# The second performer of an image tower: strided planes and half-height taps in place of gathered patches

**Profiler page.** How to read it: one execution, slowest core, us unless ns; L and a number is a source line. 1 busy time by engine, 2 the same in 40 slices (tenths; PEclk the granted TensorE clock), 3 DMA queues, 4 the chain that set the end, 5 groups by cost and what they waited for, 6 DMA issues and landing times.

```text
span 1294.1 us, 24170 instructions
## 1 busy us (share of the span) xinstructions
PE 1096.5 (85%) x7632; PEld 853.3 (66%) x7632; DVE 926.5 (72%) x4060; ACT 644.0 (50%) x1605; POOL 456.1 (35%) x411
## 2 busy tenths in 40 slices
PE   2699999999885995899999656799989898989975
PEld 1467777776663663666666335688878888888864
DVE  2266666766666975788888523779999898989972
ACT  0235444445334884565655335446655565556421
POOL 1113444324426761121122421234534444454422
PEclk9999999999886996999999686789999999999987
DMA  5322222220000000000000010000000000000000
GB/s 149 98 69 72 67 79 68 69 66 2 1 1 1 1 1 1 1 1 0 0 0 1 31 46 1 1 4 3 5 5 3 5 3 5 3 5 3 7 7 6
DMA packets 20853, 28.69 MB, mean 22 GB/s; under 512 B 3759, under 2 KB 20208, under 8 KB 20786
## 3 DMA queue, kind: packets, MB, share of 16 engines
q1 hardware_dynamic: 19114, 25.07, 6.7%
q10 hardware_dynamic: 1672, 2.77, 0.8%
HBM read 26.01 MB, written 1.82 MB: 22 GB/s over the span
## 4 chain that ended last, share of the span: by engine, by line
PE 30%; DVE 28%; issue 21%; POOL 8%; ACT 6%; SPq 3%; DMA 2%; ACTq 2%; POOLq 0%; DVEq 0%
DVE work L1033 6%; PE psum L1559 5%; DVE late L1383 4%; PE psum L1555 4%; PE psum L1790 3%; POOL late L563 3%; DVE work L1144 2%; DVE late L1371 2%; DVE late L1303 2%; PE psum L1678 2%; PE psum L1692 2%; DMA late<-in_x 2%; ACT late L661 2%; SPq L413 2%; PE psum L1585 2%
## 5 line engine op out<-in xcount | busy, mean ns | idle before, releaser
L1514 PE MATMUL psum<-a_wcat,work 128*121 128x258 f32 (+1 forms) x640 | 170.6, 404 | 30.4 <-DVE work L1144 30.4
L563 POOL TENSOR_TENSOR late<-late,kmask 96x648 f32<-96x648 f32 x88 | 117.3, 1344 | 156.4 <-ACT late L862 156.1
L1033 DVE SCALAR_TENSOR_TENSOR work<-psum,rstd,work 126x256 f32<-126x256 f32 x256 | 108.8, 479 | 81.1 <-PE psum L1559 81.1
L1514 PEld LDWEIGHTS psum<-a_wcat,work 128*121 128x121 f32 (+1 forms) x640 | 112.1, 189 | 70.6 <-issue 35.7
L1559 PE MATMUL psum<-work,late 128*126 128x256 f32 x512 | 130.7, 399 | 0.0
L692 ACT ACTIVATE work<-work 126x512 f32<-126x512 f32 x64 | 40.6, 634 | 156.0 <-DVE work L1033 156.0
L1559 PEld LDWEIGHTS psum<-work,late 128*126 128x126 f32 x512 | 93.4, 192 | 34.1 <-issue 22.6
L1790 PE MATMUL psum<-late 96*108 96x216 f32 x528 | 105.0, 348 | 0.0
L1790 PEld LDWEIGHTS psum<-late 96*108 96x108 f32 x528 | 90.9, 175 | 4.9
L469 POOL TENSOR_TENSOR y_mem<-work 126x512 f32<-126x512 f32 x32 | 40.6, 1270 | 149.5 <-DVE work L1066 149.5
L431 POOL TENSOR_TENSOR rstd<-var_eps,neg_half 121x2 f32<-121x2 f32 x32 | 22.6, 706 | 186.3 <-DVE var_eps L1123 186.3
(11 more groups left out here) (219 smaller groups left out, 2679.6 us busy)
## 6 DMA issues: line engine op xcount, KB each, us to landing
late<-in_x SPq DMA_DIRECT2D x28, 346.5 KB
late<-in_x SPq DMA_DIRECT2D x28, 220.5 KB
late<-in_x SPq DMA_DIRECT2D x28, 110.2 KB
out<-late SPq DMA_DIRECT2D x22, 81.0 KB
late<-in_x ACTq DMA_DIRECT2D x4, 346.5 KB
late<-in_x ACTq DMA_DIRECT2D x4, 220.5 KB
work<-in_wqkv SPq DMA_DIRECT2D x2, 436.5 KB
y_mem<-in_a_w SPq DMA_DIRECT2D x1, 480.0 KB
```

What stands on the lines that cost most here:

```text
L563: nc.gpsimd.tensor_tensor(fr.kx[:, half, :].rearrange("p (i h t) -> p i h t", i=GI, h=6), keys.broadcast_to([HALF, GI, 6, T3]), kept.broad ...
L1033: last = nc.vector.scalar_tensor_tensor(out=z1[p % 2][0:NT1, 2 * c + i, 0:NW], in0=psum[0:NT1, 2 * i + h, at:at + NW], scalar=rstd1[b % 2] ...
L1514: last = nc.tensor.matmul(psum[0:st.nt, c, 0:columns], patches(st, xbuf[par], c, kk), st.wcat_all[0:rows, kk, 0:columns], start=(kk == 0), ...
```

**Timings so far.**

| | before |
|---|---|
| median of 3 runs | 1297.43 us (1296.57 to 1304.65) |
| the profiled execution, its own time | 1295.99 us |
| its span | 1294.1 us |
| TensorE matmul busy | 1096.5 us (85%) |
| VectorE busy | 926.5 us (72%) |
| ScalarE busy | 644.0 us (50%) |
| GpSimd busy | 456.1 us (35%) |
| mean granted TensorE clock | 0.936 of full speed |

**Task.**

```python
def _performer(x, n1g, n1b, kqvw, ...):
    h = _ln(x, n1g, n1b)
    kqv = h @ kqvw + kqvb
    k, q, v = (kqv[..., :EMB], kqv[..., EMB:2 * EMB], kqv[..., 2 * EMB:])
    kp, qp = (_prm_exp(k, wrand), _prm_exp(q, wrand))
    D = jnp.einsum('btm,bm->bt', qp, jnp.sum(kp, 1))[..., None]
    kptv = jnp.einsum('btd,btm->bdm', v, kp)
    y = jnp.einsum('btm,bdm->btd', qp, kptv) / (D + 1e-08)
    y = v + (y @ projw + projb)
    h2 = _ln(y, n2g, n2b)
    return y + (jax.nn.gelu(h2 @ w1 + b1, approximate=False) @ w2 + b2)

def _forward(x, a1, a2, proj_w, proj_b):
    t = _performer(_unfold(x, 7, 4, 2), *a1)
    ...
    t = _performer(_unfold(t, 3, 2, 1), *a2)
    ...
    return _unfold(t, 3, 2, 1) @ proj_w + proj_b
```

**Patch.** GpSimd copies each unit's maps, both images of a pair at once, into six planes: one for each column tap and for even and odd rows. A tap is then a contiguous run of 121 elements in a plane. TensorE takes nine taps of 64 rows for each image, one image on the lower and one on the upper half of the rows, each with weights that lie on its half (`swapped` holds those whose rows must change halves). Statistics come from the maps: ScalarE squares the maps, TensorE adds maps and squares over the channels into four column groups for four units, VectorE adds the 3 x 3 windows once for a batch of four units, and a transpose turns the result. The reciprocal root is taken for a batch. The output product is cut in two 64-row matmuls. The loops over units are written out rather than looped on the engines.

```diff
+        msq = [two_tile(P, 2, MAP1) for _ in range(2)]
+        planes = [two_tile(P, 2, PLANES) for _ in range(2)]
...
+        def pool_planes(pool, u):
+
+            if u >= 2:
+                pool.wait_ge(*k2("main", 2 * (u - 1)))
+            maps = y1_all[:, 2 * u:2 * u + 2, :].rearrange("p n (r c) -> p n r c", c=PAD1)
+            for kh, rows in ((0, S2 + 1), (1, S2)):
+                for kw in range(3):
+                    at = plane_at(kh, kw)
+                    last = nc.gpsimd.tensor_copy(
+                        planes[u % 2][:, :, at:at + rows * S2].rearrange("p n (r c) -> p n r c", c=S2),
+                        maps[:, :, kh:kh + 2 * rows - 1:2, kw:kw + 2 * S2 - 1:2])
+            last.then_inc(k["taps"], 1)
+
+        def pool_two(pool):
+            for u in range(-1, UNITS2 + 2):
+                if 0 <= u - 2:
+                    pool_back2(pool, u - 2)
+                if 0 < u + 1 < UNITS2:
+                    pool_planes(pool, u + 1)
+                if (u + 1) % 4 == 0 and u + 1 < UNITS2:
+                    pool_rstd2(pool, (u + 1) // 4)
+                if 0 <= u < UNITS2:
+                    pool_residual2(pool, u)
...
             pool.wait_ge(m["out"], two.m0)
+            nc.gpsimd.memset(summap, 0.0)
+            nc.gpsimd.memset(mp, 0.0).then_inc(x_made["set"], 1)
+            pool_planes(pool, 0)
             nc.gpsimd.memset(y2_all, 0.0).then_inc(zeroed, 1)
             pool.wait_ge(zeroed, 3)
-            pool_performer(pool, two)
+            pool_two(pool)
...
-            nc.scalar.activation(xsqbuf, xbuf[par], ACT.Square).then_inc(k["xsq"], 1)
...
+            nc.scalar.activation(msq[u % 2], y1_all[:, 2 * u:2 * u + 2, :], ACT.Square).then_inc(k["xsq"], 1)
...
-            nc.vector.tensor_reduce(
-                tapsum[par][:, 0:NCH * T2].rearrange("p (c t) -> p c t", c=NCH),
-                xsqbuf.rearrange("p (c k t) -> p c t k", c=NCH, k=NTAP), AX_X, ALU.add).then_inc(k["taps"], 1)
...
-            for kk in range(st.nk):
-                rows = krows(st, kk)
-                columns = MEAN + 1
-                last = nc.tensor.matmul(psum[0:st.nt, c, 0:columns], patches(st, xbuf[par], c, kk),
-                                        st.wcat_all[0:rows, kk, 0:columns], start=(kk == 0), stop=(kk == st.nk - 1))
-            nc.tensor.matmul(psum[0:st.nt, c, SQ:SQ + 1], tapsum[par][0:st.kp, st.nt * c:st.nt * c + st.nt],
-                             st.inv[:, 0:1], start=True, stop=True).then_inc(k["main"], 1)
...
+            for g in range(4):
+                src = y1_all[:, 2 * u + g % 2, :] if g >= 2 else msq[u % 2][:, g % 2, :]
+                last = nc.tensor.matmul(psum[32 * g:32 * g + 32, 7, 0:T1], hot[:, 32 * i:32 * i + 32],
+                                        src.rearrange("p (r c) -> p r c", c=PAD1)[:, 1:1 + S1, 1:1 + S1],
+                                        start=(i == 0), stop=(i == 3), skip_group_check=True)
+            last.then_inc(k["streams"], 1)
...
+            taps = [(kk, upper, tap) for kk, pair in enumerate(TAPS) for upper, tap in enumerate(pair)]
+            for n, (kk, upper, tap) in enumerate(taps):
+                at = plane_at(*tap)
+                for i in range(2):
+                    rows = slice(EMB * i, EMB * i + EMB)
+                    weights = two.wcat_all if i == upper else swapped
+                    last = nc.tensor.matmul(psum[0:T2, 2 * h + i, 0:MEAN], planes[u % 2][rows, h, at:at + T2],
+                                            weights[rows, kk, 0:MEAN], start=(n == 0), stop=(n == len(taps) - 1),
+                                            skip_group_check=True)
+            last.then_inc(k["main"], 1)
...
+        def pe_two(pe):
+            pe.wait_ge(x_made["swapped"], 32)
+            for u in range(-AHEAD2, UNITS2 + 2):
+                if u == -1:
+                    pe_main2(pe, 0, 0)
+                if 0 < u < UNITS2:
+                    pe_main2(pe, u, 0)
+                if 0 <= u - 2:
+                    pe_y2(pe, u - 2)
+                if (u + 1) % 4 == 0 and 0 <= u + 1 < UNITS2:
+                    pe_select2(pe, (u + 1) // 4)
+                if 0 <= u < UNITS2:
+                    pe_main2(pe, u, 1)
+                if 0 <= u - 1 < UNITS2:
+                    pe_kvq2(pe, u - 1)
+                if u + AHEAD2 < UNITS2:
+                    pe_streams2(pe, u + AHEAD2)
+                if 0 <= u - 1 < UNITS2:
+                    pe_mp2(pe, u - 1)
```

More of the change, by code:

```diff
@@ L34 @@
 NW = 4 * EMB
+UNITS2, AHEAD2 = B // NCH, 5
+EVEN, ODD = (S2 + 1) * S2, S2 * S2
+PLANES = 3 * (EVEN + ODD)
 NTAP = 5
@@ L181, in build @@
         two_tile = carver(work)
-        xbuf = [two_tile(P, NCH * NTAP * T2) for _ in range(2)]
-        xsqbuf = two_tile(P, NCH * NTAP * T2)
-        tapsum = [two_tile(P, NCH * P) for _ in range(2)]
+        msq = [two_tile(P, 2, MAP1) for _ in range(2)]
+        planes = [two_tile(P, 2, PLANES) for _ in range(2)]
+        summap = two_tile(P, PAD1, PAD1)
+        across = two_tile(P, PAD1, S2)
+        window = two_tile(P, S2, S2)
         z = [two_tile(P, NCH, MEAN) for _ in range(2)]
@@ L190, in build @@
         kv = two_tile(EMB + 1, NCH, M)
-        qT = two_tile(P, NT1)
-        mp = two_tile(P, NCH, EMB + 1)
+        qT = two_tile(P, T2)
+        mp = two_tile(P, 2 * (EMB + 1))
         yn = two_tile(P, NCH, EMB)
+        gel = [two_tile(P, NCH * P) for _ in range(2)]
+        swapped = sb("swapped", [P, NTAP, MEAN])
+        hot = sb("hot", [P, 4 * 32])
+        stat2 = sb("stat2", [P, 4, 8])
+        sqm2 = sb("sqm2", [P, 2, 8])
+        var2 = sb("var2", [P, 2, 8])
+        var_eps2 = sb("var_eps2", [P, 2, 8])
+        rstd2 = [sb(f"rstd2_{i}", [P, 2, 8]) for i in range(2)]
         xd = sb("xd", [P, NCH, 2])
-        stat = sb("stat", [P, NCH, 2])
         sqm = sb("sqm", [P, 2 * NCH])
         var = sb("var", [P, 2 * NCH])
-        var_eps = sb("var_eps", [P, NCH])
-        rstd = sb("rstd", [P, NCH])
         var_eps_m = [sb(f"var_eps_m{i}", [P, 2 * NCH]) for i in range(2)]
@@ L234, in build @@
         slots = late[:, 0:SLOTS * 3 * XW].rearrange("p (n u t) -> p n u t", n=SLOTS, u=3)
-        square_tile = carver(xsqbuf)
+        square_tile = carver(work)
         ysq = [square_tile(P, 2 * NCH, EMB) for _ in range(2)]
@@ L256, in build @@
         for i in range(2):
-            old_input = carver(xbuf[i])
+            old_input = carver(work, 2 * 2 * MAP1 + i * 1536)
             wqkv.append(old_input(HALF + 1, 2, 3 * D))
@@ L402, in _ @@
                 load_pair(sp, p)
[L404 to L408, removed]
+            sp.wait_ge(w["mlp_set"], 2)
+            for lower, taps in ((0, NTAP - 1), (EMB, NTAP)):
+                sp.dma_start(swapped[lower:lower + EMB, 0:taps, :],
+                             two.wcat_all[EMB - lower:P - lower, 0:taps, 0:MEAN]).then_inc(x_made["swapped"], 16)
+            sp.wait_ge(*k2("y", UNITS2))
             sp.dma_start(pw, a["pw"]).then_inc(t_in, 16)
@@ L424, in _ @@
                 sp.wait_ge(res_out[par], 16 * (NG // 2 + 1))
[L427 to L464, removed]
+        def pool_rstd2(pool, b):
+            pool.wait_ge(*k2("var_eps", b + 1))
+            if b >= 2:
+                pool.wait_ge(*k2("z", 2 * 4 * (b - 1)))
+            nc.gpsimd.tensor_tensor(rstd2[b % 2][0:T2, :, :], var_eps2[0:T2, :, :],
+                                    half1[0:T2, 0:16].rearrange("p (a i) -> p a i", a=2), ALU.pow).then_inc(k["rstd"], 1)
@@ new lines, in pool_residual2, with pool_back2 @@
+        def pool_residual2(pool, u):
+            pool.wait_ge(*k2("z", 2 * u + 2))
+            if u >= 2:
+                pool.wait_ge(*k2("y", u - 1))
+            pjb = two.pjb[0:T2, :].unsqueeze(1).broadcast_to([T2, NCH, EMB])
+            nc.gpsimd.tensor_tensor(vb[u % 2][0:T2, :, :], z[u % 2][0:T2, :, V0:V0 + EMB], pjb, ALU.add
+                                    ).then_inc(k["vb"], 1)
+        def pool_back2(pool, u):
+            pool.wait_ge(*k2("yn", u + 1))
+            pool.wait_ge(*k2("vb", u + 1))
+            nc.gpsimd.tensor_tensor(y_out2[0:T2, u, :, :], yn[0:T2, :, :], vb[u % 2][0:T2, :, :], ALU.add
+                                    ).then_inc(k["y"], 1)
@@ L509, in build @@
         KV1, MP1 = 2 * M, 2 * M + 2 * NT1
+        QT2, MP2 = NCH * M, NCH * M + T2
         def per_head(x):
@@ L523, in _ @@
                 nc.gpsimd.memset(st.bias[:, ONE:ONE + 1], 1.0)
+            nc.gpsimd.memset(hot[:, :], 0.0).then_inc(x_made["set"], 1)
+            pool.wait_ge(x_made["set"], 1)
+            for at in range(2):
+                nc.gpsimd.memset(hot[EMB * at:EMB * at + EMB, at:at + 3 * 34 + 1:34], 1.0 / F2)
             nc.gpsimd.memset(scratch[0:1, 0:1], 0.0).then_inc(const_set, 1)
@@ L608, in gather_ops @@
             return last
[L610 to L617, removed]
         def gather_g(copy, it, i):
@@ L635, in act_exp @@
[L635 to L650, removed]
@@ L652, in act_mp, with act_copy, act_square2, act_sums2 @@
```

(207 more changed lines are left out.)

150 lines of the change are left out of this document (34 added, 116 removed).

**Effect.** Run time went down by 5.2%.

The changed kernel takes 1230.22 us (median of 4 runs, 1229.75 to 1232.53), the kernel before 1297.0 us (median of 4 as well): a ratio of 0.9476, 95% interval 0.9439 to 0.9513, 67 us faster. The profiled execution took 1232.53 us, its span is 1230.7 us, with a mean granted clock of 0.931.

A forecast was written before the change was run, and what follows sets the result against it. TensorE was taken to set the second performer's 13.3 us unit. About 1.5 us a unit, 24 us in all, and 8 us at the start gave 1297 - 24 - 8 = 1265 us, range 1248 to 1288.

The forecast's parts named there:

- 24 and 8 us: Second performer: about 1.5 us a unit, 24 us in all, and 8 us gained at its start.
- sums of squares: Second performer, TensorE: the tap-sum matmuls L1516 go, 4.4 / 3 = 1.5 us less a unit.
- streams: Second performer, TensorE: the four column-group streams come back at about 1.0 us a unit.
- attention, with the split output product: Second performer, TensorE: the split output product saves about 0.3 us a unit.
- waits, less those that come new: TensorE's 1 us wait a unit for VectorE goes; 0.6 us allowed for new waits behind scalar copies and batch edges.
- the price of the main product: Second performer, TensorE: 72 half-height records at 0.142 us, as in the first performer, cost 10.2 us a unit instead of 10.5.
- That TensorE sets the stage: Second performer, about 487 to 723 us: TensorE sets the 13.3 us unit, main matmuls taking 10.5 us.
- The start: First main matmul waits from 487.2 to 501.4 us; planes come sooner, statistics and GpSimd's queue delay the second unit: 8 us gained.
- The way to end slower, pairs that do not overlap: Main product: each record costs 0.24 us, main 17.5 us a unit, time about 1390 us; chance of slower 0.06.

**Why the prediction was right in direction and wrong in size.**

Main cause, outright: a unit of the second performer (four images) fell from 13.41 to 10.19 us because TensorE's row of matmuls became shorter and hardly anything holds it up any more (0.2 us a unit). Of the 3.22 us, 1.98 are the main product (9.98 to 8.0 us from start to start) and 1.11 the wait for VectorE's tap sums; the new streams (0.88) eat up what the sums of squares (0.92) free. Over 15 units this is 48.6 us, and 13.5 us came at the start of the stage, where 24 and 8 us had been forecast. The forecast added up busy times; term by term, in us gained for a unit:

| | forecast | measured, from start to start |
|---|---|---|
| main product | 0.3 | 1.98 |
| sums of squares | 1.5 | 0.92 |
| streams | -1.0 | -0.88 |
| attention, with the split output product | 0.3 | 0.09 |
| waits, less those that come new | 0.4 | 1.11 |
| unit | 1.5 | 3.22 |

**The step that failed is the price of the main product**, 10.2 us in place of 10.5 where it went from 9.98 to 8.0. The 1.7 us a unit that it misses are 25 us over 15 units, of the 35 us by which the time was missed. The price, 9.1 us for 64 half-height records of the first performer or 0.142 us a record, was the busy time of eight runs of eight records. In runs of 36 the changed kernel needs 131.8 us of busy time for 1152 records, 0.114 us each, and 4.00 us for a run from start to start, 0.111 us each. What a run of eight holds besides is seen in TensorE's timeline of the kernel before, 299 to 341 us:

```profile
301.86 0.66 PE L1585 MATMUL psum<-a_paug,work 65*128 65x65 f32 x4 [0.24 <-ACT work L712]
302.45 1.13 PE L1555 MATMUL psum<-work,late 64*126 64x256 f32 x8
303.51 1.99 PE L1559 MATMUL psum<-work,late 128*126 128x256 f32 x8
305.44 0.72 PE L1598 MATMUL psum<-work 64*126 64x130 f32 x8
305.99 1.03 PE L1555 MATMUL psum<-work,late 64*126 64x256 f32 x8
306.94 1.99 PE L1559 MATMUL psum<-work,late 128*126 128x256 f32 x8
```

Such a run is busy for 1.03 to 1.13 us, but from its start to that of the next group it takes 0.95 us behind other half-height matmuls (305.99 to 306.94) and 1.06 us behind 65-row ones (302.45 to 303.51); eight records at 0.111 us would be 0.89. So the price held the end of the last record, 0.07 to 0.08 us a run, which overlaps what comes next, and 0.06 to 0.17 us at the run's edges, which fits the changes of height there. One of the eight runs, at 332.53 us, also lay in a stretch where the granted clock fell (0.80 from 332 to 334 us, 0.50 from 334 to 336) and was busy for 1.46 us.

- **That TensorE sets the stage: right, but not alone.** (The stage ended at 731.1 us, not at the 723 us of the prediction; no term hangs on it.) The kernel before with gathers, squares and tap sums left out lost only 17.9 us of the 62.7. But the 1 us wait was the end of a loop, main of two images, variance, root, `z`, tap sums of the next unit. With only TensorE's blocks made cheaper (each image's half-height block taken at 128 rows, the upper ones zero) the stage lost 11.5 us, with the side work left out as well 41.2 us, 11.8 us more than the two apart: the change gained on both sides of the loop at once.
- **What was not seen on the old side.** The profile of the kernel before showed a lone half-height block at 8.3 / 24 = 0.346 us a record and a full-height one at 0.243, for the same columns. Taking that block at 128 rows, half of them zero, took 1.52 us off a unit without side work, 23.3 us off the stage. It is the change of height that costs: 0.19 us each on average, eight in a unit. The Trainium skill, "TensorEngine Tiling (Array Packing)", Key Properties, says that a change of the tiling mode drains the engine; that 0.19 us is in keeping with it, though the traces show the price and not the drain itself. The changed kernel has long runs of one height. The kernel with the block at 128 rows shows that 1.13 us a unit of the main product's gain come from that (9.98 to 8.85 us); the other 0.85 us of the 1.98 go with 36 slots in place of 40 (about 0.21 us a slot), which is arithmetic and was not run apart.
- **The waits: too cautious.** The prediction let 0.6 us a unit of new waits stand against 1 us that goes. Measured, TensorE was idle 2.15 of 120 us from 520 to 640 us, about 0.2 us a unit.
- **Sums of squares, streams and output product.** The sums of squares were overpriced: 4.4 us busy for 24 records gave 1.5 us a unit, but from start to start they took 0.92. This error went the other way, 0.6 us a unit. The streams, forecast at 1.0, took 0.88 of TensorE's row. The split output product gave its 0.3 us (0.52 to 0.22), but the other small products of the attention took 0.21 us longer (0.88 to 1.09).
- **The start: 8 us forecast, 13.5 measured.** GpSimd's queue held the second unit back as foreseen. Not foreseen was the clock: TensorE idled from 487 to 501.4 us, and then ran its first main product at a granted 0.50 (1.2 GHz), ten records in 4.94 us that later took 2.55. In the changed kernel the streams begin 2 us after the stage does, take the slow stretch (0.66 on average from 491 to 496 us), and the first main product runs at 1.00. How much of the 5.5 us is the clock was not run apart.
- **The way to end slower, pairs that do not overlap:** it did not happen, but it would have been real. With the taps of one image issued after those of the other, the changed kernel took 1363.28 us (one run), where about 1390 had been put on it: an unpaired record cost 0.22 us, not 0.24.

What stays open: the last 8.6 us of the stage, between the kernel before stripped of side work, half-height blocks and sums (189.8 us) and the changed kernel (181.2 us). By the traces the second unit's main product begins 27.6 us after the stage does in the first and 17.9 us in the second, which gives 9.7 us, and the changed kernel's fifteen units give 1.5 us back (10.16 us on average against 10.06); no run took them apart.

**What to carry to other kernels.**

Price a matmul by the spacing of the starts in a long run of its kind, not by the busy time of its group: busy was 40.00 of 40 us both in a kernel that lost 1.5 us of every 12.3 to changes of height and in the same kernel with every block at 128 rows, which has none of them. (The Trainium skill, "Trainium Kernel Development and Optimization", Performance Expectations, calls matmul busy time a bad metric for how close a kernel is to roofline, because matmuls are pipelined; these two runs agree in so far as busy time did not tell them apart, at 12.29 and 10.77 us a unit.) Look also at the granted clock of the window that a price is read from, and at what stands beside the run: one of the eight runs behind the price here lay partly at the lower clock. Keep blocks of one height together: pair half-height blocks in long runs on the two halves of the rows, or fill a lone one up with zeros. And where an engine waits little for another, look for the loop: with TensorE's blocks alone made cheaper the unit fell by 0.74 us of a possible 1.52, until the side work was taken out as well.

**What the runs showed of the hardware.**

- Changing between 64-row and 128-row matmuls cost about 0.19 us each time on average, in a stretch at granted clock 1.00; a lone 64-row block among 128-row ones was 0.37 us dearer than the same block with 64 rows of zeros.
- Two 64-row f32 matmuls of 257 columns on the two row halves ran at the same time through runs of 36 records: 4.00 us from start to start, about 0.22 us for a pair of records. One after the other, each record took that long by itself (two in 0.43 us).
- In the run with the taps one after the other, the granted clock fell from 1.00 to 0.50 (2.4 to 1.2 GHz) at about 704 us and stayed there to 800 us, while TensorE's matmul busy time was 19.48 to 20.00 of every 20 us up to 780 us. Before it lay some 200 us of half-height matmuls most of which did not overlap; the last wait before the fall was 0.52 us long, at about 702.5 us. In the changed kernel, with overlapping ones, the clock was 1.00 from 520 to 640 us. One run was made, so whether it happens each time is open.
- GpSimd's strided copies of 264 elements a partition took 0.44 us, and its power (the reciprocal root) of 16 elements a partition 2.9 us, of 2 elements 0.7 us.
